# Six ring places for expert weights, and a ring for transposed rows, in a block-by-expert mixture layer

### What does this kernel compute?

```python
scores = xf @ gate_w                              # 2048 x 8
top_v, top_i = jax.lax.top_k(scores, 2)
probs = jax.nn.softmax(top_v, axis=-1)
combine = zeros((t, 8)).at[arange(t)[:, None], top_i].add(probs)
h = gelu(einsum('td,edf->etf', xf, w1) + b1[:, None, :])   # d = 128, f = 512
y = einsum('etf,efd->etd', h, w2) + b2[:, None, :]
out = einsum('etd,te->td', y, combine)
```

### What does the change do?

The ring of weight places has six entries. The transposed rows `xT` are kept in a ring of three packs (twelve blocks) instead of for all 31 blocks, with a wait before a pack is overwritten. The scratch of the list building moves from the space of `xT` into that of `xg`. SyncE reads a block's expert number ahead of its wait for the place. Some semaphores elsewhere are merged into one another (in the attention layer `l0attn`, and the loads of the last attention layer share a semaphore with those of the last mixture), with the waits' thresholds adapted.

```diff
-    RING = 3
+    RING, XRING = 6, 3
...
-            a, (n * P,), (n * P,), (n * P,), (self.RING, 2 * 4 * P), (self.RING * 4,), (n,), (n,), (n,), (n,))
+            a, (n * P,), (self.XRING * GW,), (n * P,), (self.RING, 2 * 4 * P), (self.RING * 4,), (n,), (n,), (n,), (n,))
...
-            xT, (C, 2 * n), (C, n), (self.TS * E,), (C * E,), (E, self.TS), (2, 2 * E), (n, E), (C,), (C,), (C,), (C,),
+            scratch, (C, 2 * n), (C, n), (self.TS * E,), (C * E,), (E, self.TS), (2, 2 * E), (n, E), (C,), (C,), (C,), (C,),
...
     for b in range(s.BLOCKS):
         r, filled = b % s.RING, s.filled[b % s.RING]
+        e = sp.value_load(s.experts[0:1, b:b + 1], min_val=0, max_val=NE - 1)
         if b >= s.RING:
             sp.wait_ge(s.down_mm.sem, s.down_mm.at(b - s.RING + 1))
-        e = sp.value_load(s.experts[0:1, b:b + 1], min_val=0, max_val=NE - 1)
...
-                            s.xT[:, b * P:(b + 1) * P], start=True, stop=True)
+                            s.xT[:, b % (s.XRING * GT) * P:(b % (s.XRING * GT) + 1) * P], start=True, stop=True)
...
-        at = slice(c * GW, c * GW + s.pack(c) * P)
+        at = slice(c % s.XRING * GW, c % s.XRING * GW + s.pack(c) * P)
         dve.wait_ge(s.xT_ps.sem, s.xT_ps.at(c + 1))
+        if c >= s.XRING:
+            dve.wait_ge(s.up_mm.sem, s.up_mm.at((c - s.XRING + 1) * GT))
...
-        A3 = Weights(k, "l3a")
+        A3 = Weights(k, "l3a", L3w)
```

More of the change, by code:

```diff
@@ L575, in __init__ @@
         self.y_rows = xg[:, 0:self.CHOICES * P].rearrange("p (c t d) -> p c t d", c=2, d=P)
-        C, E = self.CHOICES, NE
+        C, E, scratch = self.CHOICES, NE, xg
         (marks, self.lane, self.below, self.ones, self.numbers, self.steps, self.own, self.spare, M, sel) = carve(
@@ L2163, in __init__ @@
         self.rows_a = k.sem(f"{n}_rows_a")
-        self.spread = k.sem(f"{n}_spread")
+        self.columns = k.sem(f"{n}_columns")
         self.qk_mm = k.sem(f"{n}_qk_mm")
@@ L2168, in __init__ @@
         self.middle = k.sem(f"{n}_middle")
-        self.scaled_w = k.sem(f"{n}_scaled_w")
+        self.prepared = k.sem(f"{n}_prepared")
         self.v_out = k.sem(f"{n}_v_out")
@@ L2174, in __init__ @@
         self.parts = k.sem(f"{n}_parts")
-        self.stored = [k.sem(f"{n}_stored{b}") for b in range(B)]
-        self.zeroed = k.sem(f"{n}_zeroed")
+        self.stored = k.sem(f"{n}_stored")
         self.stacked = [k.sem(f"{n}_stacked{i}") for i in range(self.SLOTS)]
         self.vg = k.sem(f"{n}_vg")
-        self.biased_q = k.sem(f"{n}_biased_q")
         self.ring_full = k.sem(f"{n}_ring_full")
@@ L2242, in store @@
         for i in range(3):
-            sp.dma_start(dq[:, i, :, cols], s.split[:, 0, i, cols]).then_inc(s.stored[b], 16)
+            sp.dma_start(dq[:, i, :, cols], s.split[:, 0, i, cols]).then_inc(s.stored, 16)
         sp.wait_ge(s.parts, 4 * b + 4)
-        sp.dma_start(dk[:, :, cols], s.split[:, 1, :, cols]).then_inc(s.stored[b], 16)
+        sp.dma_start(dk[:, :, cols], s.split[:, 1, :, cols]).then_inc(s.stored, 16)
     def load(slot, head, b):
@@ L2267, in turn @@
                 load(q, (t + 1) * (s.SLOTS // B) + q // B, q % B)
-    sp.wait_ge(s.zeroed, 1)
+    sp.wait_ge(s.prepared, 2)
     for b in range(B):
@@ L2279, in full_sync @@
         store(b)
-        sp.wait_ge(s.stored[b], 16 * 4)
+        sp.wait_ge(s.stored, 16 * 4 * (b + 1))
     max_rows(0, 0)
@@ L2288, in full_pool @@
     pool.wait_ge(s.w.loaded, s.w.loads)
-    pool.tensor_scalar(s.w.wg[:, 0, :], s.w.wg[:, 0, :], s.DH ** -0.5, None, ALU.mult).then_inc(s.scaled_w, 1)
-    pool.wait_ge(s.scaled_w, 1)
+    pool.tensor_scalar(s.w.wg[:, 0, :], s.w.wg[:, 0, :], s.DH ** -0.5, None, ALU.mult).then_inc(s.prepared, 1)
+    pool.wait_ge(s.prepared, 1)
     pool.wait_ge(s.front.hot_made, L0Moe.MT)
     pool.wait_ge(s.numbered.sem, s.numbered.at(1))
-    pool.memset(s.stack[64:96, :, 1, :], 1.0).then_inc(s.zeroed, 1)
-    pool.wait_ge(s.zeroed, 1)
+    pool.memset(s.stack[64:96, :, 1, :], 1.0).then_inc(s.prepared, 1)
+    pool.wait_ge(s.prepared, 2)
     pool.wait_ge(s.norm.ready.sem, s.norm.ready.at(NG // B))
-    pool.memset(s.vs[:, :, :, :], 1.0).then_inc(s.zeroed, 1)
-    pool.wait_ge(s.zeroed, 2)
+    pool.memset(s.vs[:, :, :, :], 1.0).then_inc(s.prepared, 1)
+    pool.wait_ge(s.prepared, 3)
     for b in range(B):
@@ L2351, in turn @@
                     pool.wait_ge(s.loaded_k[slot], 16 * (3 if slot < 2 else 6))
-                for half in range(B):
-                    pool.wait_ge(s.stored[half], 16 * 4)
+                pool.wait_ge(s.stored, 16 * 4 * B)
             if first and q < 3:
@@ L2371, in full_tensor @@
     pe.wait_ge(w.loaded, w.loads)
-    pe.wait_ge(s.scaled_w, 1)
+    pe.wait_ge(s.prepared, 1)
     def turn_rows(g):
@@ L2544, in full_scalar @@
     act.wait_ge(w.loaded, w.loads)
-    act.wait_ge(s.spread, 1)
+    act.wait_ge(s.columns, 2)
     for g in range(NG):
@@ L2577, in full_scalar @@
     rows_out(1)
-    act.wait_ge(s.biased_q, 1)
+    act.wait_ge(s.columns, 1)
     high(0)
@@ L2646, in full_vector @@
     st.done(dve.tensor_scalar(w.scaled[:, 0:1], w.cols[:, 4:5], s.DH ** -0.5, None, ALU.mult))
-    dve.tensor_scalar(w.scaled[:, 1:2], w.cols[:, 7:8], s.DH ** -0.5, None, ALU.mult).then_inc(s.biased_q, 1)
+    dve.tensor_scalar(w.scaled[:, 1:2], w.cols[:, 7:8], s.DH ** -0.5, None, ALU.mult).then_inc(s.columns, 1)
     mean, rstd = spread(dve, st, k.stat, k.small, 0, NT, D, mean=True, inner=True)
     k.stats_given = False
-    dve.scalar_tensor_tensor(k.small[:, 5, :], mean, -1.0, rstd, ALU.mult, ALU.mult).then_inc(s.spread, 1)
+    dve.scalar_tensor_tensor(k.small[:, 5, :], mean, -1.0, rstd, ALU.mult, ALU.mult).then_inc(s.columns, 1)
     for t in range(NT):
```

### What did one profiled run look like?

How to read it: one execution, slowest core, us unless ns; L and a number is a source line. 1 busy time by engine, 2 the same in 40 slices (tenths; PEclk the granted TensorE clock), 3 DMA queues, 4 the chain that set the end, 5 groups by cost and what they waited for, 6 DMA issues and landing times.

```text
span 2309.0 us, 38832 instructions
## 1 busy us (share of the span) xinstructions
PE 2049.9 (89%) x13192; PEld 1283.4 (56%) x13192; DVE 1477.2 (64%) x4188; ACT 999.5 (43%) x1872; POOL 262.5 (11%) x408
## 2 busy tenths in 40 slices
PE   7999999989976499999999989865998899998898
PEld 4423333336765366666666656664675467675576
DVE  6789999956533466666666655443356445877676
ACT  4267777763323255555555543331332333442133
POOL 2261111110152000000000000621000000000000
PEclk8999999998989799999999998988898899999999
DMA  6200000000145100000000001354000000000000
GB/s 219 65 29 26 26 26 26 25 21 16 37 131 165 51 1 1 0 0 0 0 0 0 0 1 33 94 153 136 40 1 1 0 1 1 1 1 1 1 1 19
DMA packets 62911, 78.07 MB, mean 34 GB/s; under 512 B 18954, under 2 KB 36637, under 8 KB 62016
## 3 DMA queue, kind: packets, MB, share of 16 engines
q1 hardware_dynamic: 57536, 67.18, 9.5%
q0 software_dynamic: 4672, 8.99, 1.6%
q10 hardware_dynamic: 576, 0.26, 0.1%
HBM read 64.14 MB, written 10.88 MB: 32 GB/s over the span
## 4 chain that ended last, share of the span: by engine, by line
PE 77%; DVE 9%; issue 7%; ACT 4%; DMA 2%; SPq 1%; ACTq 0%; DVEq 0%; POOL 0%; POOLq 0%
PE ps L417 12%; PE ps L401 12%; PE ps L976 6%; PE ps L2471 5%; PE ps L942 5%; PE ps L2434 5%; PE ps L2455 5%; PE ps L959 3%; PE ps L762 3%; PE ps L773 3%; PE ps L926 2%; DVE x L1158 1%; ACT arena L1078 1%; PE ps L1905 1%; PE ps L988 1%
## 5 line engine op out<-in xcount | busy, mean ns | idle before, releaser
L417 PEld LDWEIGHTS ps<-l_w,arena 128*128 128x128 f32 x2560 | 344.7, 196 | 174.4 <-issue 164.5
L417 PE MATMUL ps<-l_w,arena 128*128 128x128 f32 x2560 | 347.2, 280 | 14.4 <-DVE x L518 12.6
L2721 DVE TENSOR_REDUCE arena<-ps 128x1 f32<-128x512 f32 x512 | 325.9, 685 | 37.0 <-PE ps L2434 37.0
L401 PE MATMUL ps<-xnT,l_w 128*128 128x512 f32 x640 | 342.1, 619 | 3.7 <-ACT xnT L265 3.7
L2626 ACT ACTIVATE arena<-ps 128x1024 f32<-128x1024 f32 x256 | 252.6, 1023 | 99.7 <-PE ps L2455 99.0
L1140 DVE TENSOR_REDUCE arena<-ps 128x1 f32<-128x128 f32 (+7 forms) x256 | 178.7, 750 | 158.8 <-PE ps L948 158.8
L518 DVE SCALAR_TENSOR_TENSOR x<-ps,comb,x 128x128 f32<-128x128 f32 x576 | 162.2, 345 | 147.0 <-PE ps L417 144.9
L466 ACT ACTIVATE arena<-ps,l_b 128x512 f32<-128x512 f32 x192 | 131.7, 687 | 226.1 <-PE ps L401 225.8
L1086 ACT ACTIVATE arena<-ps 128x512 f32<-128x512 f32 (+1 forms) x192 | 85.5, 489 | 250.4 <-PE ps L959 250.3
L1078 ACT ACTIVATE arena<-ps,arena 128x128 f32<-128x128 f32 (+7 forms) x256 | 187.2, 746 | 13.3 <-DVE arena L1140 13.3
L2434 PE MATMUL ps<-arena 72*128 72x512 bf16 x512 | 183.5, 387 | 1.6 <-DVE arena L2721 1.1
(11 more groups left out here) (446 smaller groups left out, 2783.5 us busy)
## 6 DMA issues: line engine op xcount, KB each, us to landing
arena<-in_l_w SPq DMA_DIRECT2D x124, 256.0 KB, 3.0
l_w<-in_l_w SPq DMA_DIRECT2D x2, 2048.0 KB, 14.2
l_w<-in_l_w SPq DMA_DIRECT2D x4, 1024.0 KB, 12.5
arena<-s_parts_q SPq DMA_DIRECT2D x28, 144.0 KB
arena<-s_parts_k SPq DMA_DIRECT2D x28, 144.0 KB
arena<-l_y_rows SPq DMA_DIRECT2D x12, 256.0 KB, 5.2
s_parts_q<-arena SPq DMA_DIRECT2D x6, 256.0 KB, 3.3
s_parts_k<-arena SPq DMA_DIRECT2D x2, 768.0 KB, 4.7
```

The source lines that it names most:

```text
L401: pe.matmul(k.ps[:, n % 2, :], w.w1[:, e, f * P:(f + 1) * P], k.xnT[:, g * GW:(g + 1) * GW], start=True, stop=True).then_inc(s.hidden_mm.s ...
L417: ins = pe.matmul(k.ps[:, 2 + e % 4, j * P:(j + 1) * P], w.h[:, n % 2, j * P:(j + 1) * P], w.w2[:, e, f, :], start=(f == 0 and j == 0), st ...
L2721: dve.tensor_reduce(s.nm2[:, place, qt, half:half + 1], k.ps[:, bank, :], AX.X, ALU.max, negate=True)\
```

### How long did it take before?

| what | value |
| --- | --- |
| median of 3 runs | 2325.17 us (2318.47 to 2332.31) |
| the profiled execution's own time | 2311.14 us |
| its span in the trace | 2309.0 us |
| TensorE busy (matmuls) | 2049.9 us, 89% of the span |
| VectorE busy | 1477.2 us, 64% |
| ScalarE busy | 999.5 us, 43% |
| mean rate of the transfers | 34 GB/s over the span, some 160 in the block loops |
| the first block loop | first up product 646.2 us, last scatter issued 759.85 us |
| read-back of the rows issued | 762.12 us |

### What was predicted before the run?

The prediction took the refill of a ring place to bound the block loop, then bytes at 2.55 us per block. About 33 us gained per stage, 66 us for two, gave 2259 us, range 2236 to 2290.

### Did it help?

The kernel now needs 4.5% less time.

The kernel after the change takes 2220.09 us (median of 4 runs, 2214.82 to 2222.86), the kernel before 2322.62 us (4 runs): a ratio of 0.955, with an interval of 0.9513 to 0.9587. That is 102.5 us less; 66 us less were forecast, and the time lies under the range of 2236 to 2290 us.

What follows compares the result with a forecast made beforehand.

Steps and rivals of the forecast that it cites:

- The mechanism: Block loop of the two sparse layers: blocks wait 5.14 us for a place's refill; six places end this wait.
- a bound of 9.5 us for three blocks: Block loop with three places: two other pairs of products cover a 5.14 us refill, so three blocks take at least 9.5 us.
- the choice of the new limit: Block loop with six places: among products, issue cadence and bytes, bytes win, at 2.55 us per block.
- the pair of products: TensorE in the block loop: up and down product take 1.13 + 1.06 us, 2.19 us, plus about 0.15 us of transposes.
- the issuer of the transfers: Queue in the block loop: issue cadence of 2.09 us per block, with the expert number off the path.
- the bytes: Transfers in the block loop: about 630 KB per block, taking 2.55 us if the DMA share climbs to 0.85.
- way to a slower end: Row scatters in each stage: crowded transfers stretch them to 5 us apiece, giving 2461 us; chance of slower 0.02.
- wait for gathered rows: First blocks of each loop: they still wait for gathered rows, which takes a few us off the gain.
- 33 us for each loop: Each block loop: 31 blocks in 79 us instead of 114, less a few us for first blocks, gains about 33 us.

### Why the direction was right and the size wrong

**What made the kernel faster is the number of places for weights.** Each block's weights are fetched into one place of a ring, and a place is filled again when the down product of its block is done. Six places with everything else of the change gave 2220 us, and six places without the early read 2218.29 us; three places with the early read gave 2286.75 us, and three without it 2311.34 us, as before the change (ratio 1.0001). Before, a block had to wait until the weights of its place had come: 5.14 us from the end of the down product that freed the place to the up product that used it again. With three places a block took 3.60 us in the first loop, with four 2.46 us, with six 2.14 us; TensorE's idle time ahead of the up products fell from 83.7 to 16.0 us over both loops.

**The mechanism was named, and its size follows from the order on TensorE.** The forecast said that blocks wait for the refill of a place and that six places end this wait, and so it was. It let two other pairs of products cover a refill and came to a bound of 9.5 us for three blocks, 3.2 us per block, against 3.6 to 3.7 measured. What it missed is that TensorE takes the up product of block b+1 ahead of the down product of block b. If that up product waits for its own weights, the down product behind it waits too, and with it the moment at which the place comes free. So only two periods, not three, hold the 5.14 us and about 2.0 us of products: 3.6 us per block, as measured. With four places three periods have to hold it, an estimate of 2.4 us; 2.46 us was measured, with a refill that took 5.32 us. This is why the fourth place alone took 60 us off both loops and the fifth and sixth together 16 us.

**The step that failed is the choice of the new limit.** The forecast compared the pair of products (2.19 us and the transposes), the issuer of the transfers (2.09 us) and the bytes, and said that bytes win: 630 KB per block, a DMA share that climbs to 0.85, hence 2.55 us per block and 79 us per loop. Measured are 2.14 us and loops of 72.2 and 71.4 us. Two errors made that term. The bytes of a block are 526 KB of weights and 65 KB for the scatter, 592 KB together; the 630 KB came from the rate of one window times the mean period of the whole loop, and that window carried its blocks faster than the mean. And the share went to 0.96 at 306 GB/s; at that rate 592 KB take an estimated 1.93 us, less than the issuer's 2.09 us. The runs show that bytes are not the limit: with half of the second weight matrix left out, a quarter of the weight bytes, the share fell to 0.79 and a block still took 2.11 us.

**The limit now is the engine that issues the transfers.** The forecast had the number, 2.09 us from block to block, and it was the smallest of its three terms. In the kernel after, that engine, SyncE, takes 2.09 us for a block when nothing holds it up, and 2.33 and 2.25 us on the mean of the two loops; in the round shown, the refill of a place is issued 3.7 us after the place is free. The first loop's period of 2.14 us is shorter than that mean because the up products begin with six blocks loaded ahead and use them up. With the bias transfer, one of the three issues per block, taken away from the seventh block on, a refill was issued 0.18 us after its place came free in most rounds, and the period went to 1.94 us and the loops to 64.8 and 63.7 us, with up products 1.78 us apart: there the products are the limit. Why some issues take longer than 0.34 us, and whether the issuer's time goes by issues or by packets, stays open.

**The pair of products was sized too large.** The forecast added 1.13 and 1.06 us. In the trace the second starts 0.97 us or less after the first, since their records overlap; a pair takes 1.78 us, and with a quarter of the transposes for a pack about 1.9 us. This error counts too: with the bytes alone put right, the forecast's sum for the products, about 2.34 us, would have stood above the issuer's 2.09 us.

**The early read was expected off the path, and with six places that is right.** It gained nothing there. With three places it is worth 1.3%: it brings the issue from 0.82 to 0.18 us after the down product. So the two parts of the change do not add up: each alone helps, and the places make the read needless.

**What was feared did not come.** The forecast's way to a slower end was row scatters stretched to 5 us apiece, which would hold back the end of the loop. The first blocks were expected to wait for gathered rows; in the kernel after, blocks 2 to 8 follow each other with no pause at all, so those early waits were waits for places too. The scatters kept up (the read-back follows the last scatter by 2.3 us, as before), and the ring of transposed rows, the moved scratch and the merged semaphores cost nothing.

**The sum.** Forecast were 33 us for each loop. The traces give 43.8 and 47.2 us, 91 us for both, of which the rest of the change has none. That is 25 us more than forecast. The forecast was high by 39 us, and the other 14 us come from its start: it took the 66 us from a median of 2325.17 us, while the traced execution of the kernel before took 2311.14 us and its median in later comparisons was 2315.04 and 2313.3 us. The same spread between executions of the kernel before is in the 102.5 us by which the medians differ.

### What carries over to other kernels?

For a ring of buffers, count how many periods really cover a refill: if an in-order engine puts the next block's first product ahead of this block's last one, one place is lost, and a ring of three works like one of two, as it did here. When a wait for a place goes, the next limit may be the engine that issues the transfers: add up its time per block, issues and register reads together, and compare with the work per block before looking at bandwidth, and take out or merge its small transfers first. A high DMA share does not prove that bytes are the limit; leave a part of the bytes out and see whether the period moves.

### What did the runs show of the hardware?

A share of 0.96 is not one rate. The kernel after moved 306 GB/s at that share in one window, and the kernel without the later bias transfers 330 GB/s at the same share.

An issue can itself take longer. It is 0.33 to 0.38 us as a rule, and at most 0.60 us in the loops of the kernel before, but some in the kernel after took 1.16 us, and one 2.15 us. Timeline of the kernel after:

```profile
661.82 2.15 SPq L613 DMA_DIRECT2D arena<-in_l_b  x1
...
696.68 1.16 SPq L611 DMA_DIRECT2D arena<-in_l_w  x1
```

Bytes alone do not explain it: with half of the second weight matrix left out, one still took 1.70 us, and with three places and the early read, at 3.48 us per block, one took 1.26 us. The cause is not shown.

The Trainium skill's page "DMA: Bandwidth & Descriptors", section "Issuing engines are not separate DMA queues", says that the time to initiate transfers is usually small relative to the transfer itself. For one transfer the trace agrees: its issue takes 0.34 us, and it lands about 3.3 us after the issue. But the transfers overlap and the issues do not: three issues and the read of the expert number take 2.09 us per block, and this sequence sets the period.

The granted clock of TensorE was lower in parts of the loops before. Windows of the kernel before, at the start of its first loop, where up products waited up to 2.69 us for weights, and 40 us later:

```profile
646.00:666.00 20.00, 15.83 (x89) 15.14 (x90) 7.01 (x23) 6.48 (x23) 15.22 (x16) 0.69 0.56 136
686.00:706.00 20.00, 11.19 (x90) 10.35 (x90) 9.08 (x31) 5.72 (x20) 6.47 (x6) 1.00 0.52 150
```

The granted clock is 0.69 in the first, and some up products of this stretch took 2.05 us, at the lower level of 1.2 GHz, instead of 1.13 us at 2.4 GHz. In the second it is 1.00, although up products waited up to 2.38 us there too and TensorE was busy for less of the time. So waits of this length do not lower the clock each time; what decides is not shown. In the kernel after, the first window of the loop has 0.91 and the next two 1.00. The products of both loops took 79.6 + 74.8 = 154.4 us before and 69.0 + 67.2 = 136.2 us after. So up to 18 us of the gain are products that ran at the higher clock once the long waits had gone; part of that was hidden behind the refill before, and no run takes the two apart. The Trainium skill's page "TensorE: Matmul & The Clock Gate", section "HAM oscillation — how this bites in real kernels", says that waits for transfers between short groups of matmuls bring the clock down again and again; the first window agrees, and the second, with its clock of 1.00 between waits, does not show it.
